# The opening of the expert tiles laid anew, and the last batch's turns and router moved between tiles

## The edit

Opening: TensorE turns the last batch's d in the last step, ahead of the products h, in banks of the first ring, and VectorE takes its maxima there (b_dmax) ahead of f_h. GpSimd does clamp_root and scale_d ahead of the gathers. VectorE does b_s between the two halves of the one-hot tables, b_scale ahead of the copies of x, and the quantization of a between the two copies. TensorE spreads s2 and r2 ahead of the list's products and does 36 instead of 48 warm-up transposes. ScalarE copies the turned x of tile 1 ahead of the first silu.

Between the tiles: TensorE turns x2's tiles 0 and 1 behind tile 5's down product (before: ahead of tile 6's), tiles 2 and 3 ahead of tile 6's (before: ahead of tile 7's), and does the router ahead of tile 7's down product (before: behind it). ScalarE copies the turned tiles 2 and 3 behind tile 6's output instead of ahead of tile 7's.

```diff
-for n, u in enumerate(u for u in BACK if u != ("slot", 0)):
+DOWNS = [("d", c) for c in range(CF)]
+for n, u in enumerate(FRONT[:-NT] + DOWNS + FRONT[-NT:]):
+    r = n % FRONT_RING
+    LAST_PLACE[u] = (r, n // FRONT_RING + 1, len(range(r, len(FRONT), FRONT_RING)))
+for n, u in enumerate(u for u in BACK if u not in [("slot", 0)] + DOWNS):
...
-        WARM = 12
+        WARM = 9
...
# VectorE (b_max split into b_dmax and b_amax)
                     b_stats(b)
                     hot_codes(0)
+                if is_last(f):
+                    b_dmax(L)
                 if f is not None:
                     f_h(f)
...
                 taken(dve, L - 1, ("pre", 0))
-                for k in range(2):
-                    hot_slots(k)
-                    hot_codes(k)
+                hot_slots(0)
+                hot_codes(0)
+                b_s(L)
+                hot_slots(1)
+                hot_codes(1)
...
-            b_max(L)
+            b_amax(L)
             early_lists()
             early_turns()
-            b_s(L)
+            b_scale(L)
             dve.wait_ge(r_tables, 1)
             x_to_sbuf(0, 0)
+            quantize(L, ab, aiv, asc_done, aq_done)
             x_to_sbuf(1, 1)
-            b_scale(L)
             h_tile(0, 0)
-            quantize(L, ab, aiv, asc_done, aq_done)
...
# ScalarE
-                if not is_late(g + 1):
+                if not is_late(g + 1) and g != 0:
                     x_turned(g + 1, 1 - s)
...
                 if g == 6:
                     b_turned(L, range(0, 2))
-                if g == 7:
-                    b_turned(L, range(2, 4))
...
# ScalarE, last_batch_after
+                if g == 6:
+                    b_turned(L, range(2, 4))
                 if g == 7:
                     b_logits(L)
...
             x_turned(0, 0)
+            x_turned(1, 1)
             silu_high(0, 0)
...
# GpSimd
+            clamp_root(L)
+            scale_d(L)
             pool.wait_ge(rows_st, 1 + 16 * L)
             pool.wait_ge(x1_st, 16 * L)
             pool.wait_ge(r_lists, 1)
...
-            clamp_root(L)
             gather(0, 0)
             gather(1, 1)
             gather(2, 2)
             gather(3, 3)
-            scale_d(L)
...
# TensorE, step_rows
                     spread(f, ("ws", 0), wsc, O1 // P)
+                    if is_last(f):
+                        pe.wait_ge(d_ld, L * 16 + 16)
+                        turned(L, "d", d_in, CF)
...
# TensorE, last_batch_within
                 if g == 6:
-                    b_turn(L, range(0, 2))
+                    b_turn(L, range(2, 4))
                 if g == 7:
-                    b_turn(L, range(2, 4))
+                    b_router(L)
...
# TensorE, last_batch_after
-                if g == 7:
-                    b_router(L)
+                if g == 5:
+                    b_turn(L, range(0, 2))
...
-            pe.wait_ge(d_ld, L * 16 + 16)
-            turned(L, "d", d_in, CF)
             turned(L, "a", ab, CF, a_done)
             for i in range(NT):
                 taken(pe, L, ("h", i))
+            pe.wait_ge(s2_done, L * 2 + 2)
+            spread(L, ("s2", 0), s2v, CF)
+            spread(L, ("r2", 0), r2v, CF)
             make_slots(1, bank[3][:, 0:P])
...
-            pe.wait_ge(s2_done, L * 2 + 2)
-            spread(L, ("s2", 0), s2v, CF)
-            spread(L, ("r2", 0), r2v, CF)
```

More of the change, by code:

```diff
@@ L343, in w_share, with is_last @@
             return range(O1 // P if first(f) else 1)
+        def is_last(f):
+            return isinstance(f, int) and f == B - 1
         def row_after(f):
@@ L559, in f_h, with b_dmax @@
                                                         ALU.mult, ALU.mult), ("h", i))
-            def b_max(b):
+            def b_dmax(b):
                 for c in range(CF):
@@ L565, in b_max, with b_amax @@
                 inverse_max(b, dmax, dinv, dinv_done, [("d", c) for c in range(CF)])
+            def b_amax(b):
                 for c in range(CF):
@@ L758, in step_rows @@
                 if b is not None:
-                    b_max(b)
+                    b_dmax(b)
+                    b_amax(b)
                 if f is not None:
```

## What the kernel has to compute

```python
x = x + tanh(g_xattn) * attn(layernorm(x), fside, ctx)   # per batch: two int8 SmoothQuant linears
x = x + tanh(g_ffn) * moe(layernorm(x), router, w1, w3, w2)

def linear(x, w):                      # SmoothQuant
    s  = sqrt(max(amax(|x|, 0), EPS) / max(amax(|w|, 0), EPS))
    xs, ws = x / s, w * s
    x_scale, w_scale = amax(|xs|, -1) / 127, amax(|ws|, -1) / 127
    return round(xs / x_scale) @ round(ws / w_scale).T * x_scale * w_scale.T

def attn(x, gate_up, down):
    gate, up = split(linear(x, gate_up))
    return linear(silu(gate) * up, down)

def moe(x):                            # 8 experts, the best 2 of each token, softmax of the two
    return sum(weight[n, e] * ((silu(x @ w1[e]) * (x @ w3[e])) @ w2[e]))
```

## Where the time went without the edit

| | |
|---|---|
| runs | 422.1, 423.15, 422.18 us; median 422.18 |
| the profiled execution | 423.72 us, span 421.9 us |
| busy share of the span | PE 77%, DVE 62%, POOL 60%, ACT 54%, PEld 49% |
| chain that ended last | PE 41%, DVE 8%, issue 6%, ACT 5%, DMA 1%, POOL 1% |

### One profiled run, no edit

How to read it: one execution, slowest core, us unless ns; L and a number is a source line. 1 busy time by engine, 2 the same in 40 slices (tenths; PEclk the granted TensorE clock), 3 DMA queues, 4 the chain that set the end, 5 groups by cost and what they waited for, 6 DMA issues and landing times.

```text
span 421.9 us, 7464 instructions
## 1 busy us (share of the span) xinstructions
PE 326.0 (77%) x2056; PEld 207.4 (49%) x2057; DVE 261.1 (62%) x794; ACT 227.7 (54%) x373; POOL 254.7 (60%) x226
## 2 busy tenths in 40 slices
PE   0638747775669746883889999989989999999960
PEld 0626634464546634572655556445445555555520
DVE  3594998979988899938453632674654444443420
ACT  2777579975898869940166474544322332332330
POOL 1592579878698878861813965474544555555440
PEclk9856688979799688965799998999999999999996
DMA  8747443667157643222315576377556556767652
GB/s 283 243 139 241 166 153 101 217 231 254 47 155 244 221 131 99 99 102 103 103 30 99 83 179 120 60 183 139 105 89 116 103 101 108 122 125 119 110 74 25
DMA packets 33255, 57.20 MB, mean 136 GB/s; under 512 B 2956, under 2 KB 13452, under 8 KB 33228
## 3 DMA queue, kind: packets, MB, share of 16 engines
q0 software_dynamic: 8736, 20.77, 27.9%
q1 hardware_dynamic: 24492, 36.09, 25.4%
HBM read 38.11 MB, written 18.75 MB: 135 GB/s over the span
## 4 chain that ended last, share of the span: by engine, by line
PE 41%; DVE 8%; issue 6%; ACT 5%; DMA 1%; POOL 1%; POOLq 0%; DVEq 0%; ACTq 0%
PE bank L1541 10%; PE bank L1542 10%; PE bank L1547 10%; PE bank L1535 4%; ACT arena L1085 2%; PE bank L1570 2%; ACT arena L1079 2%; DVE bank L462 1%; PE bank L1434 1%; PE bank L1676 1%; DMA out<-arena 1%; PE bank L1427 1%; DVE arena L603 1%; PE bank L1417 1%; PE bank L1451 1%
## 5 line engine op out<-in xcount | busy, mean ns | idle before, releaser
L1391 POOL DMA_INDIRECT out<-arena x39 | 61.7, 1582 | 81.8 <-ACT arena L1215 33.8
L1427 PE MATMUL bank<-consts,arena 128*128 128x128 f32 x384 | 70.9, 343 | 31.5 <-ACT arena L1085 14.0
L1427 PEld LDWEIGHTS bank<-consts,arena 128*128 128x128 f32 x384 | 57.7, 177 | 43.4 <-issue 24.7
L1541 PE MATMUL bank<-w,arena 128*128 x156 | 60.2, 386 | 2.4 <-ACT arena L1170 1.5
L1542 PE MATMUL bank<-w,arena 128*128 x156 | 60.2, 386 | 0.0
L1175 ACT ACTIVATE arena<-bank 128x256 f32<-128x256 f32 x39 | 14.9, 382 | 77.4 <-PE bank L1547 77.4
L1370 POOL DMA_INDIRECT arena<-rows,arena x39 | 39.7, 1019 | 11.2 <-issue 10.2
L974 DVE COPY arena<-bank 128x256 int32<-128x256 int32 x39 | 16.5, 424 | 41.9 <-PE bank L1570 41.9
L1547 PE MATMUL bank<-w,arena 128*128 x156 | 40.0, 379 | 0.0
L1249 POOL TENSOR_TENSOR w<-arena,w 128x1024 f16<-128x1024 f32 (+1 forms) x16 | 34.4, 2158 | 5.1 <-ACT arena L1069 5.1
L462 DVE TENSOR_REDUCE bank<-bank 128x1 f32<-128x512 f32 x48 | 30.7, 692 | 5.2 <-PE bank L1427 4.1
(11 more groups left out here) (188 smaller groups left out, 693.2 us busy)
## 6 DMA issues: line engine op xcount, KB each, us to landing
arena<-in_L_ffn_w SPq DMA_DIRECT2D x24, 512.0 KB, 4.2
arena<-in_x SPq DMA_DIRECT2D x7, 1024.0 KB, 5.6
rows<-arena SPq DMA_DIRECT2D x4, 1056.0 KB, 4.5
arena<-in_fside_BxS2xS SPq DMA_DIRECT2D x4, 1024.0 KB, 6.3
out<-arena SPq DMA_DIRECT2D x4, 1024.0 KB, 7.1
arena<-in_ctx SPq DMA_DIRECT2D x4, 512.0 KB, 3.5
arena<-in_x SPq DMA_DIRECT2D x4, 256.0 KB, 3.2
arena<-rows,arena POOLq DMA_INDIRECT x39, 4.4
```

Source lines behind the costliest of these rows:

```text
L1391: pool.indirect_dma_start(out_rows, bass.IndirectOffsetOnAxis(list_s[:, g:g + 1], 0), yo[s], None, compute_op=ALU.add).then_inc(scattered[ ...
L1427: ins = nc.tensor.transpose(ps[:, i * P:(i + 1) * P], src[:, i, c * P:(c + 1) * P], ident)
L1541: nc.tensor.matmul(ps, lhs(0, c), rhs(c, 0), start=c == 0, stop=False)
```

## A guess before measuring

TensorE was taken to bound the expert tiles, and a chain of VectorE, GpSimd and the first gather the stretch before them. 422.18 - 3.9 (opening) + 3.25 (middle) = 421.5 us, range 418.8 to 424.8.

## Timing with the edit

New time over old: 1.0119, so slower.

The changed kernel took 427.13 us (median of 6 runs, 426.08 to 431.62) against 422.4 us for the kernel before, run beside it: ratio 1.0119, 95% interval 1.0086 to 1.0152, so slower by 3.6 to 6.4 us. Forecast were 421.5 us and a range up to 424.8. The profiled executions have spans of 421.9 and 425.0 us.

What follows compares the result with a forecast made beforehand.

Steps and rivals of the forecast that it cites:

- opening: Stretch ahead of the first expert tile, up to the second gate-up: predicted 3.9 us shorter.
- middle: Expert tiles 5 to 7 with the turns of x2 and the router: predicted 3.25 us longer.
- The SmoothQuant ratio of the last batch's second linear 2.1 us sooner: Opening, VectorE: with d reduced inside the previous step, the ratio is ready near 191.65 instead of 193.73, 2.1 us sooner.
- 0.4 us given back: Opening, VectorE: the two small instructions of b_s, now ahead of the lists, cost about 0.4 us.
- 0.9 us for GpSimd's clamp_root: Opening: clamp_root, 0.70 us, leaves the path between list and first gather with its gap, saving 0.9 us.
- 1.3 us from ScalarE's copy of x: Opening: copy moved ahead of the first silu removes about 1.3 us of the second gate-up's 1.48 us wait.
- strongest way to the other side: First gate-up at half clock after fewer warm-up transposes and a gather wait: loses some 2.6 us, giving 424.1 us.
- The wait for the normalization: End of tile 5: TensorE waits 1.35 us for ScalarE to normalize the rows of x2's first two turns.
- The wait for the ring buffer: Second pair of x2's turns waits until ScalarE copies the first pair out of two ring buffers: another 1.9 us.
- The router, moved ahead of tile 7's down product, brings nothing back: No gain: ScalarE takes the logits behind scaling tile 7's output, and the down product now follows the router.

## Afterwards

### Why the prediction was wrong

The main cause: the kernel became slower, 1.2%, because TensorE, which runs its program in order and is the bound between the tiles, now meets the turns of x2 before ScalarE is ready for them. In the changed kernel's trace it waits 1.17 us for the normalized rows at the end of tile 5 and 2.00 us in tile 6 for a buffer of the ring that the turns pass through, and with what hangs on these waits 4.3 us are lost. With the same opening and the same early router but the turns placed where nothing has to be waited for, the kernel took 0.9990 of the time before (0.9957 to 1.0022); with the turns and the router moved under the old opening it took 1.0077 (1.0048 to 1.0107).

The forecast was 422.18 - 3.9 (opening) + 3.25 (middle) = 421.5 us, an opening that pays for the middle. Both waits, their places and who ends them were named rightly; the terms were mis-sized, each to the good, and the chance of a slower kernel, 0.26, was too low. In the traces opening and middle come to -2.0 + 6.4 = +4.4 us where the forecast had -0.65. Of these 5.1 us, 1.9 lie in the opening, 1.1 in the two waits and 2.1 in the middle beside them, of which some 1.7 are the clock.

**The opening's term failed: -3.9 us forecast, -2.0 in the trace** (27.35 to 25.33 us from the last token code to the turn of a; 1.7 to 2.4 us less than before in the five other kernels with this opening). The time alone doesn't show the gain: with the new opening and the old middle the kernel took 0.9975 of the time before (0.9941 to 1.0009). Step by step:

- The SmoothQuant ratio of the last batch's second linear 2.1 us sooner, because d is reduced in the step before: right, 3.74 to 1.57 us behind the last code.
- 0.4 us given back for the two small instructions ahead of the lists: it was 0.74 (6.61 to 7.35 us from the ratio to the list's cast). The two took 0.26 us. The other 0.48 us are a meeting of engines: GpSimd's scaling of d, moved ahead of the gathers, runs from 193.87 to 196.70, and beside it a VectorE comparison with both inputs in SBUF took 0.69 us instead of 0.30 and a smaller instruction of that kind 0.28 instead of 0.18; a comparison with an input in PSUM still took 0.30. All six traces with this opening show 0.69 or 0.70 us for that comparison; no run left the scaling at its old place. The Trainium skill, "SBUF — State Buffer", section "Who interferes with whom", says that a VectorE instruction with two SBUF inputs contends with a GpSimd instruction that reads SBUF. The trace agrees, 0.69 against 0.30 us.
- 0.9 us for GpSimd's clamp_root, 0.70 us long, and its gap, taken from between list and gather: it was 0.18 (1.31 to 1.13 us from the start of the cast to the gather). Without it GpSimd still needs 0.95 us from the end of the cast to the gather (0.95 or 0.96 in all six traces), and the profile shows no work of GpSimd in that time. clamp_root seems to have covered most of that; no run took the two apart.
- From the first gather to the first gate-up, where nothing was forecast, 6.40 instead of 6.89 us.
- 1.3 us from ScalarE's copy of x moved ahead of the first silu: the wait of 1.48 us is gone, but the first gate-up itself ran at half clock, 204.6 to 208.0 us, so that the second one starts 3.96 instead of 4.24 us behind the first: 0.28 us gained. Its twelve products at 0.22 us each would be 2.6 us, so by this estimate the clock took some 1.4 us here. This was the largest miss in the opening. Ahead of the fall TensorE had been busy for 0.92 of 3.10 us, between 36 warm-up transposes and the first products. All six profiled kernels with this opening have such a spell over the first gate-up, the two with the old opening none. The forecast had this as its strongest way to the other side, at 2.6 us, and left it out of the sum. It came, and left 0.28 of the 1.3 us. No kernel with this opening kept the 48 transposes, so what part the shorter warm-up has in it stays open.
- 0.36 us were lost between the second gate-up and the turn of a; TensorE waits 0.21 us there for the low half of tile 0's h.

**The middle's term failed too: +3.25 us forecast, +6.44 in the trace.** The wait for the normalization cost 1.71 us instead of 1.35: 1.17 us ahead of the turns, and 0.48 us more within them, which stop once more for the second tile's rows (normalized at 244.48, turned from 244.53). The wait for the ring buffer cost 2.60 us instead of 1.9. What was mis-sized there lies behind ScalarE's copies. They ended 2.3 us behind the turn of x (251.05 against 248.72), sooner than the 2.8 us in the kernel before (251.87 against 249.09), and 1.9 is what these 2.8 leave when 0.88 us of turns are taken off, as if the turns were done when the copies are. In the trace the turns ended 0.78 us behind the last copy, and the down product started another 0.37 us later.

Of the other 2.1 us some 1.7 are the clock, which the forecast did not price in the middle at all: two spells of 3.4 us at 1.2 GHz instead of one. What part of it belongs to the change stays open. One spell began right behind the ring wait, and with that wait filled by transposes the clock stayed at 1.00 there, but the spell around the router grew from 3.4 to 6.8 us and the time was 1.0115 of the time before, where the changed kernel took 1.0119. With both waits and the old router place the profiled execution had no such spell at all, and the kernel with the new opening and the old middle, which does not wait for the turns, had 6.8 us of it. Over eight profiled kernels it is 0, 3.4 or 6.8 us, without order in the waits. The layout alone does not set the clock: of ten runs of the kernel with both waits and the old router place five had a granted clock of 0.881 to 0.893 over the span and took 423.6 to 424.6 us, the other five 0.867 to 0.873 and 425.6 to 429.6 us. In which stage the slower five lost it, no trace shows.

**The router, moved ahead of tile 7's down product, brings nothing back: right.** With the router early and the turns placed without waits the kernel took 0.9990 of the time before, against 0.9975 with the new opening alone, intervals that overlap widely. ScalarE takes the logits at 264.67 us, behind the scaling of tile 7's output at 264.08, as forecast; the router had ended 2.5 us before.

**The range failed by adding errors of one sign.** The traces' +4.4 us for opening and middle lie inside the 3.6 to 6.4 us by which the kernel became slower. The steps were taken at the size the old trace showed for them, while most had something next to them that filled the place: an issue time behind the removed instruction, the turns and an issue time behind the copies, a slow clock behind the removed wait.

### What to carry to other kernels

Before moving work earlier on an engine that is the bound and runs in order, list for each moved piece who produces its input and who frees its buffer, and count every task that stands in that producer's own program ahead of it; a piece that is half a tile early is a wait for the whole engine. Count the moved piece itself too: behind its wait it still has to run. A removed instruction can give back less than its length, as clamp_root did (0.18 us of 0.9), and a wait removed ahead of TensorE's first products gives back only what the clock leaves. When a profile's difference is near 1%, look at the granted clock of both traces in short stretches first, compare stages from a common event rather than from the start, and look at where the profiled execution lies among the kernel's other runs.

### What the runs showed of the hardware that was not expected

- In the kernel before TensorE was busy for 3.00 of the 3.00 us from 257 to 260, with the router's products, and from 260.0 to 263.4 it ran at 1.2 GHz all the same; its clock had been at 2.4 GHz since 205.4 us.
- The first indirect gather starts 0.95 us behind the end of the cast that releases it; with an instruction of 0.70 us between them it came 1.13 us behind.
